# Two graph layers on one core: the last window sums reach their node tiles by selection matrices

### What does this kernel compute?

```python
h = jnp.maximum(_layernorm(x, axis=-1), 0.0)
x = x + _L0_gnn_ref(h, node_vec1, src, dst, edge_attr_4, edge_attr_12, ...)
h = jnp.maximum(_layernorm(x, axis=-1), 0.0)
x = x + _L1_gnn_ref(h, src, dst, edge_attr_64, edge_attr_4, ...)
return x
# within a layer:
h_s, h_v = _irreps_linear(s_in, v_in, lin1_w0, lin1_w1)
es = h_s[edge_src]
ev = h_v[edge_src]
...
agg = jax.ops.segment_sum(edge_x, edge_dst, num_segments=n)
```

### Which lines change?

For the last two node tiles, `t - 1` and `t`, the last two quads' sums no longer go through HBM. A selection matrix, 1 where a row of `sums` belongs to a row of the tile, is made in the setup (`sel`, `sel_last`); TensorE multiplies it by the sums, and VectorE adds the product from PSUM. What earlier quads stored is still loaded (`add_loaded`). The last aggregation moves ahead of the transposes of the group before; the second layer's first weight matmuls move behind the last tile; the last tile has its own small buffers, so that its normalization runs interleaved with that of the tile before; the last four tiles have row buffers of their own. `by_sup_f`, a buffer of the setup, moves into `Pr`. The cut diff:

```diff
+        sel = sb("sel", [P, 2 * TR])
+        sel_last = sb("sel_last", [WIN, TR])
+        sums_last = sb("sums_last", [WIN, F])
...
+                    pool.iota(row_i[:, :], [[1, 2 * TR]], base=TR * (NTILE - 2), channel_multiplier=0).then_inc(consts, 1)
...
+                def rows_of_last_sums(dve):
+                    dve.wait_ge(consts, 8)
+                    dve.tensor_copy(row_f[:, :], row_i[:, :])
+                    g0 = QUAD * (NQUAD - 2)
+                    for j in range(QUAD):
+                        rows = slice(j * WIN, (j + 1) * WIN)
+                        dve.scalar_tensor_tensor(out=sum_row[rows, 0:1], in0=base_f[rows, g0 + j:g0 + j + 1], scalar=float(-NPAD - j * WIN), in1=g_dead[rows, :], op0=ALU.add, op1=ALU.add)
+                    dve.scalar_tensor_tensor(out=sum_row[0:WIN, 1:2], in0=base_f[0:WIN, NSUP - 1:NSUP], scalar=float(-NPAD), in1=g_dead[0:WIN, :], op0=ALU.add, op1=ALU.add).then_inc(d_chain, 1)
+                def select_last_sums(dve):
+                    dve.wait_ge(d_chain, 8)
+                    dve.tensor_scalar(sel[:, :], row_f[:, :], sum_row[:, 0:1], None, ALU.is_equal)
+                    dve.tensor_scalar(sel_last[:, :], row_f[0:WIN, TR:2 * TR], sum_row[0:WIN, 1:2], None, ALU.is_equal)
-                vector_late = [output_weights_0, output_weights_1, smallest_dst, largest_dst, window_check]
+                vector_late = [output_weights_0, output_weights_1, smallest_dst, largest_dst, window_check, rows_of_last_sums, select_last_sums]
...
                                 load_sums(last - 2)
-                                starts = [first_row(NQUAD - 2, j) for j in range(QUAD)] + [first_row(NQUAD - 1, j) for j in range(LAST)]
-                                for j in range(QUAD):
-                                    store_sums(NQUAD - 2, j, starts[j])
-                                for j in range(LAST):
-                                    store_sums(NQUAD - 1, j, starts[QUAD + j])
-                                windows_stored(last - 1)
+                                load_sums(last)
                                 load_sums(last - 1)
-                                windows_stored(last)
-                                load_sums(last)
                                 then()
...
+                            def output_last():
+                                pe.wait_ge(e.tr_done, NSUP)
+                                output_matmuls(L, slice(0, LAST)).then_inc(e.sum_ps, 1)
+                            def select_sums(t, rows, of, start, stop):
+                                return nc.tensor.matmul(selected_ps(t), rows, of, start=start, stop=stop)
...
                                 last, t = NSUP - 1, NTILE - 1
-                                transposes(last - 1, (last - 1) % 2)
-                                if n == 0:
-                                    node_transposes(t - 3, last)
+                                if n == 0:
                                     pe.wait_ge(n_row, t - 3)
                                 aggregate(NQUAD - 1, 0)
+                                transposes(last - 1, (last - 1) % 2)
+                                if n == 0:
+                                    node_transposes(t - 3, last)
                                 output(NQUAD - 2)
+                                pe.wait_ge(e.sum_done, NQUAD - 1)
+                                select_sums(t - 1, sel[:, 0:TR], sums[:, :], True, True).then_inc(sel_ps, 1)
                                 transposes(last, last % 2, NQUAD - 1)
-                                output(NQUAD - 1)
+                                select_sums(t, sel[:, TR:2 * TR], sums[:, :], True, False)
+                                output_last()
                                 if n == 0:
                                     node_project(t - 3, NSUP)
-                                    for u in (t - 2, t - 1):
+                                pe.wait_ge(e.sum_done, NQUAD)
+                                select_sums(t, sel_last[:, :], sums_last[:, :], False, True).then_inc(sel_ps, 1)
+                                if n == 0:
+                                    for u in range(t - 2, t + 1):
                                         tile(u, NSUP)
                                 then()
-                                if n == 0:
-                                    tile(t, NSUP)
...
                                 act.wait_ge(n_proj, t + 1)
-                                wait_for(act, e.tile_out, 16 * t)
-                                wait_for(act, n_skip, t)
-                                act.activation(n_rows[:, :], node_projected(), ACT.Copy).then_inc(n_row, 1)
+                                if not row_slot(t):
+                                    wait_for(act, e.tile_out, 16 * t)
+                                    wait_for(act, n_skip, t)
+                                act.activation(n_rows[row_slot(t)][:, :], node_projected(), ACT.Copy).then_inc(n_row, 1)
...
+                                if n == 0:
+                                    node_norm(t - 3)
                                 transposed(NQUAD - 2, QUAD - 1)
-                                if n == 0:
-                                    node_norm(t - 3)
+                                pack(last, last % 2)
+                                if n == 0:
                                     node_transposed_out(t - 3)
-                                pack(last, last % 2)
                                 window_sums(NQUAD - 2)
                                 transposed(NQUAD - 1, 0)
-                                window_sums(NQUAD - 1)
+                                if n == 0:
+                                    node_norm(t - 2)
+                                window_sums_last()
                                 if n == 0:
                                     node_row(t - 3)
                                     for u in range(t - 2, t + 1):
-                                        node_norm(u)
                                         node_transposed_out(u)
+                                        if u < t:
+                                            node_norm(u + 1)
                                         node_row(u)
...
+                            def add_selected(t):
+                                x_t = x1_tile(t)
+                                dve.wait_ge(e.half_added, 2 * t - (NTILE - 2) + 2)
+                                dve.wait_ge(sel_ps, 2 * n + t - (NTILE - 3))
+                                if n == 0:
+                                    last = dve.scalar_tensor_tensor(out=x_t, in0=selected_ps(t), scalar=z1[:, t:t + 1], in1=x_t, op0=ALU.mult, op1=ALU.add)
+                                else:
+                                    last = dve.tensor_tensor(x_t, selected_ps(t), x_t, ALU.add)
+                                last.then_inc(e.added, 1)
...
                                     node_scales(t - 2)
+                                    add_loaded(t - 1)
+                                    add_selected(t - 1)
+                                    node_stats(t - 1)
+                                    add_loaded(t)
+                                    node_moments(t - 1)
+                                    for k in range(NEWTON // 2):
+                                        node_rstd(t - 1, k)
+                                    add_selected(t)
+                                    node_stats(t)
...
                                 else:
                                     multiply(NQUAD - 1, 0)
-                                    for u in range(t - 2, t + 1):
-                                        for h in range(2):
-                                            add_half(u, h)
+                                    for h in range(2):
+                                        add_half(t - 2, h)
+                                    add_loaded(t - 1)
+                                    add_loaded(t)
+                                    add_selected(t - 1)
+                                    add_selected(t)
```

More of the change, by code:

```diff
@@ L314, in first_phase @@
                 by_sup = tmp("by_sup", [FG, QUAD * SUP], I32)
-                by_sup_f = tmp("by_sup_f", [FG, QUAD, SUP])
+                by_sup_f = Pr[0:FG, :, :, :].rearrange("p b c w -> p (b c w)")[:, 0:QUAD * SUP].rearrange("p (q e) -> p q e", q=QUAD)
                 b_i = tmp("b_i", [FG, 3, QUAD], I32)
@@ L326, in first_phase @@
                 z69 = tmp("z69", [NTILE, TR])
+                row_i = tmp("row_i", [P, 2 * TR], I32)
+                row_f = tmp("row_f", [P, 2 * TR])
+                sum_row = tmp("sum_row", [P, 2])
                 w12r = tmp("w12r", [NEF, RN])
@@ L789, in main_phase @@
             n_row, n_skip = sem("n_row"), sem("n_skip")
+            n_last, sel_ps = sem("n_last"), sem("sel_ps")
             ZERO1 = 16 * (NTILE + 2)
@@ L804, in slot, with row_slot, selected_ps @@
```

(117 more changed lines are left out.)

2 lines of the change are left out of this document (removed).

### What does the profiler show before the change?

The page is one execution under the profiler, slowest core; times in us unless marked ns, Lnnn a source line. Parts: engine busy times, 40 slices in busy tenths (PEclk is TensorE's granted clock), DMA queues, the critical chain, the costliest instruction groups (busy, mean ns, idle before and its releaser), DMA issues.

```text
span 2243.5 us, 77386 instructions
## 1 busy us (share of the span) xinstructions
PE 2068.4 (92%) x20430; PEld 1473.5 (66%) x20430; DVE 1543.7 (69%) x5108; ACT 1279.7 (57%) x6723; POOL 1611.5 (72%) x1719
## 2 busy tenths in 40 slices
PE   7889999999999999999988999999999999999997
PEld 5666666666666666667655666666666666666665
DVE  4367777777777777777756677667666766676674
ACT  5555556555655555565544565556555555555564
POOL 4277777777777777777737777777777777777774
PEclk9999999999999999999978999999999999999999
DMA  8444444444444444444423444444444444444443
GB/s 238 132 127 132 127 125 132 131 127 126 132 130 126 127 133 129 121 132 131 126 75 90 106 109 112 109 105 110 111 107 107 111 108 106 110 111 108 106 111 80
DMA packets 247100, 267.85 MB, mean 119 GB/s; under 512 B 73648, under 2 KB 209257, under 8 KB 246927
## 3 DMA queue, kind: packets, MB, share of 16 engines
q0 software_dynamic: 82976, 147.77, 26.5%
q1 hardware_dynamic: 143304, 107.46, 16.7%
q10 hardware_dynamic: 20775, 12.08, 1.9%
HBM read 219.44 MB, written 47.64 MB: 119 GB/s over the span
## 4 chain that ended last, share of the span: by engine, by line
PE 68%; issue 10%; DMA 7%; POOL 5%; DVE 3%; SPq 2%; ACT 1%; DVEq 0%; ACTq 0%; POOLq 0%
PE aps L841 23%; PE wps L819 12%; PE wps L821 8%; PE tps L867 7%; PE tps L1164 5%; POOL G L1084 5%; PE hps L814 4%; DMA G<-table,idx 3%; DVE Pr L828 2%; PE tps L868 2%; PE tps L1166 2%; PE aps L1190 2%; DMA accin<-acc 2%; DMA acc<-sums 1%; PE aps L1189 1%
## 5 line engine op out<-in xcount | busy, mean ns | idle before, releaser
L1084 POOL DMA_INDIRECT G<-table,idx x1662 | 1574.4, 947 | 560.4 <-issue 459.0
L841 PE MATMUL aps<-Pr,S 128*32 128x160 f32 (+1 forms) x13296 | 703.6, 334 | 42.9 <-DVE Pr L828 27.3
L841 PEld LDWEIGHTS aps<-Pr,S 128*32 128x32 f32 x13296 | 442.9, 110 | 228.3 <-issue 156.6
L828 DVE TENSOR_TENSOR Pr<-wps,G 128x288 f32<-128x288 f32 x1385 | 549.5, 446 | 0.0
L1481 DVE TENSOR_TENSOR wps<-wps,meta_sb 128x96 f32<-128x96 f32 x552 | 144.8, 262 | 406.0 <-PE wps L821 203.2
L821 PE MATMUL wps<-tp_sb,query 64*128 64x224 f32 x1662 | 390.6, 368 | 0.0
L1315 ACT ACTIVATE agg_sb<-aps 128x64 f32<-128x64 f32 x554 | 122.1, 220 | 414.1 <-PE aps L841 388.8
L1487 DVE TENSOR_TENSOR S<-wps,meta_sb 128x384 f32<-128x384 f32 x552 | 307.0, 556 | 67.7 <-DVE wps L1481 46.9
L830 DVE TENSOR_TENSOR Pr<-wps,G 128x384 f32<-128x384 f32 x554 | 303.3, 547 | 58.3 <-DMA G<-table,idx 42.6
L821 PEld LDWEIGHTS wps<-tp_sb,query 64*128 64x128 f32 x1662 | 290.8, 187 | 62.7 <-issue 59.8
L846 ACT ACTIVATE agg_sb<-aps 32x32 f32<-32x32 f32 x1662 | 312.9, 188 | 19.4
(11 more groups left out here) (152 smaller groups left out, 1849.9 us busy)
## 6 DMA issues: line engine op xcount, KB each, us to landing
query<-query_t SPq DMA_DIRECT2D x139, 192.0 KB
G<-table,idx POOLq DMA_INDIRECT x1662
rad<-split_d SPq DMA_DIRECT2D x417, 54.0 KB
accin<-acc SPq DMA_DIRECT2D x138, 113.8 KB
acc<-sums SPq DMA_DIRECT2D x554, 20.0 KB
acc<-zero POOLq DMA_DIRECT2D x20, 400.0 KB, 4.9
acc<-zero ACTq DMA_DIRECT2D x69, 113.8 KB
split_d<-rad_p SPq DMA_DIRECT2D x70, 108.0 KB
```

Source lines behind the costliest of these rows:

```text
L828: return dve.tensor_tensor(out_p[:, :, col:col + 3 * V1].rearrange("p c (d v) -> p c d v", d=3), w[:, :, w_col:w_col + V1].unsqueeze(2).br ...
L841: return nc.tensor.matmul(out_ap, s_ap, p_ap[:, cols], start=start, stop=stop, tile_position=tile)
L1084: pool.indirect_dma_start(out=G[:, j, c, :], out_offset=None, in_=table[n][:, :], in_offset=bass.IndirectOffsetOnAxis(ap=idx[:, j, c:c + 1 ...
```

### How fast was the old version?

| | |
|---|---|
| time, median of 3 | 2251.17 us (2250.86 to 2262.45) |
| profiled execution | 2245.58 us, its span 2243.5 us |
| TensorE matmul busy | 2068.4 us, 92% |
| VectorE, ScalarE, GpSimd busy | 1543.7, 1279.7, 1611.5 us |
| chain that ended last | PE 68%, issue 10%, DMA 7%, POOL 5%, DVE 3% |

### What did the forecast say?

The prediction took TensorE to bound nearly the whole span, with waits setting the end of each layer. It summed 8 + 4.5 - 1 = 11.5 us saved, so 2239.7 us, range 2233 to 2246 us.

### What happened to the run time?

Change in run time: -0.96%.

The changed kernel takes 2230.46 us (median of 7 runs, 2225.52 to 2240.33), the kernel before 2252.43 us in the same comparison (7 runs): ratio 0.9904, 95% interval 0.9877 to 0.9932. That is 21.6 us less, between 15.3 and 27.7 us.

A forecast was written before the change was run, and what follows sets the result against it.

The forecast's parts named there:

- The first layer's end: The drain between the layers: last row store near 1174, 6.5 us earlier at the low clock, perhaps 8 us if partly faster.
- the price of the output matmuls: At the end of the first layer: two output groups of about 3.3 us each at the low clock.
- the selections: At the end of the first layer: three selections of some 0.5 us, bringing the last sums to VectorE near 1164.
- three tiles of 2.6 us: At the first layer's end, after the last sums reach VectorE: three tiles of about 2.6 us each end near 1172.
- The interleaved roots: At the first layer's end: most of one serial normalization on VectorE is taken away; no separate size given.
- The second layer's end: Two store waits, another store and a load leave the chain, against a selection of about 0.4 us: 4.5 us earlier.
- The setup: Before the layers: eight small VectorE operations are added, costing about 1 us if exposed.
- What bounds the loops: In the body of both layers: TensorE bounds the kernel over nearly all of its span, and the change leaves it untouched.

### Why the prediction came out too small

The main cause: the last sums no longer make the trip into HBM and back at the two places where nothing else can run. With the stores and loads put back in both layers, and all else as changed, the first layer's end takes 24.7 us in place of 19.6 us and the second's 19.7 us in place of 13.1 us, 11.8 us together; the kernel then takes 2245.58 us, a ratio of 0.9978 (0.9959 to 0.9996) to the kernel before in place of 0.9904 (0.9877 to 0.9932). All parts of the change together shrink the two ends by 17.3 us of the 21.6 us measured: counted from the last but one aggregation of a layer, the first from 31.1 to 19.6 us, the second from 18.8 to 13.1 us.

The direction and the places were right: the prediction put the gain at the two ends, and no gain shows elsewhere that can be told from none. Its sum was 8 + 4.5 - 1 = 11.5 us, and its range of 2233 to 2246 us did not hold 2230.46 us. Term by term:

- **The first layer's end, 8 us forecast, 11.6 us measured.** The step that failed is the price of the output matmuls. It took both groups at the low clock, about 3.3 us each; in the changed kernel they took 1.35 + 0.48 and 1.27 + 0.39 us, at a granted clock of 1.00 (2.4 GHz):

```profile
1163.00:1168.00 5.00, 4.44 (x26) 2.96 (x26) 3.88 (x18) 2.59 (x13) 0.00 (x0) 1.00 0.39 105
```

  (us, busy us of PE, PEld, DVE, ACT and POOL with counts, granted clock, DMA share, GB/s.) The last sums were forecast to reach VectorE 14.7 us after the last but one aggregation (1164 - 1149.34) and reached it after 9.9 us (1169.92 - 1160.00). Of these 4.8 us the two groups give 3.1 us (6.6 - 3.5); their start (3.4 us after that aggregation) and the selections (1.4 us) came as forecast, and the other 1.6 us lie in some 3 us for which the forecast names no operation. Forecast at the low clock was 6.5 us; the 8 us in the sum were its allowance for a part at the faster speed, and the clock gave back more. From VectorE to the last row store it took 7.9 us, where three tiles of 2.6 us had been forecast: the length was right, but it was made of 2.3 us of addition and normalization, two tiles and a copy, and the third tile ran beside them.
- **What the 11.6 us are made of.** Put back one at a time into the changed kernel: the trip through HBM costs 5.2 us, the second layer's weight matmuls ahead of the last tile 2.2 us (one run), the old place of the last aggregation 1.6 us. That is 9.0 us. The other 2.6 us were not isolated, but the rows of the kernel before name two places:

```profile
1153.45 1.34 PE aps L841 x24
...
1157.23 0.83 PE tps L868 x2
...
1167.77 1.80 issue
```

  The first is the clock: with the old drains it fell to 0.50, the last aggregation took 1.34 us and the first output group 2.43 + 0.83 us, against 1.02 us and 1.35 + 0.48 us in the kernel with the trip put back alone. That is 1.8 us. The second is the one row buffer: for 1.80 us the copy of a tile's rows waits, and the normalized values of the next tile wait behind it on ScalarE from 1169.18 us, when VectorE had them ready, to 1169.90 us. Buffers of their own could give back these 0.7 us. Both figures are estimates from the traces; neither was tried alone.
- **The interleaved roots.** The prediction took most of one normalization on VectorE off the path. With the roots one after the other the ratio is 0.9914 (0.9893 to 0.9934), the same within what can be measured. In that run's trace each tile's shift, the last value of its normalization, is ready 1.8 us or more before TensorE takes the tile, so these operations are hidden behind the matmuls of the tile ahead; there the clock was low, and at the full clock this is not shown. In the changed kernel the interleaving even ties the last tile but one to the last tile's sums: its shift comes at 1171.44 us, where its own sums had been added by 1166.64 us.
- **The second layer's end, 4.5 us forecast, 5.7 us measured.** The mechanism was as told: in the old rows a store wait of 2.38 us, a store of 1.41 us and a load of 2.15 us; in the new ones two selections of 0.51 and 0.52 us. From the start of the output matmuls to the last addition it is 11.5 us before and 6.6 us after, 4.9 us less. The other 0.8 us lie ahead of them, where the last aggregation ran at the low clock before and at the full one after, which no step of the prediction holds:

```profile
2226.33 2.72 PE aps L841 x18
...
2226.08 1.50 PE aps L877 x18
```

  The Trainium skill, in "DMA: Bandwidth & Descriptors", section "Anatomy of one DMA — SWDGE (gpsimd) path", gives a DMA a fixed cost of about 2.0 us, mostly the wait until the write is confirmed. That path is GpSimd's, and these transfers are SyncE's; the 20 KB stores in the chains here took 1.39 to 2.98 us, the shortest of them less than that cost.
- **The setup, 1 us forecast.** Not exposed: with the setup's additions alone the first radial load comes at 104.94 us, against 106.20 us before, and the time is 0.9986 of the time before (0.9968 to 1.0004).
- **What bounds the loops.** The prediction said TensorE, by its 92%. The rows say the gathers of GpSimd: in the second layer of the kernel before the 831 gathers start from 1180.46 to 2219.85 us, 1.25 us apart and never more than 1.41 us, where one takes 0.95 us and the issue between them 0.30 us. They pause for nothing, and 1039.4 us of the loop's 1041.4 us are theirs. This entered no term, since both ends lie behind the last gather.

The 11.6 us depend on where the count starts. From the first layer's last gather to the second layer's first it is 34.7 us before and 26.6 us after, only 8.1 us less, because in the second trace TensorE was further behind that gather when it began the last but one aggregation (7.1 us, against 3.6 us). In the kernel with the new drain in the first layer alone it was 3.6 us behind as well, and this stretch took 23.2 us, 11.5 us less than before.

With 17.3 us the time would have been 2252.43 - 17.3 = 2235.1 us, inside the range. The interval of the measured gain, 15.3 to 27.7 us, holds that; the 4.3 us between it and the median stay open, and it took both, the ends' 5.8 us above the forecast and these 4.3 us, to leave the range. The loops of the eight traces can't settle them: the first loop takes 1043.1 us in the kernel before and 1045.7 to 1054.5 us in all others, among them the kernel with unchanged drains (1046.5 us), whose median time is not longer. That the setup's moved buffers make the loops faster is neither shown nor excluded: with the additions alone the kernel was 3.2 us faster (0.9 us slower to 7.2 us faster), and with the trip put back, which keeps them, it was 5.0 us faster by the ratio, where its two ends alone give 5.5 us.

### What carries over to other kernels?

At the end of a stage, where no other work is left, follow the last value and count every trip through memory on its way: a small matmul by a selection matrix (about 0.5 us here) replaced a store, its wait and a load (about 5 us). When such a trip goes, look at what it hid, in this case the next layer's matmuls standing ahead of the last tile (2.2 us). Price a chain of matmuls at both clocks, as the rows show them: here that was 3.3 or 1.8 us for a group. Compare executions by the stretch that was changed, not by their spans: here the spans differed by 5 us, the stretches by 17 us.

### What did the runs show of the hardware?

The granted clock at the first layer's end is not settled by the order of the matmuls alone. With the old drains it fell to 0.50 (1.2 GHz) just as the output matmuls began, as this window of the kernel before shows:

```profile
1154.00:1159.00 5.00, 4.56 (x24) 3.09 (x16) 0.90 (x5) 1.21 (x6) 0.00 (x0) 0.50 0.01 3
```

With the old order of the last aggregation in the changed kernel, and the same 4.1 us between the last two aggregations, it stayed at 1.00. In the run with the roots one after the other, where TensorE waited for the last gather, it fell again, after a window in which TensorE was busy for 1.46 of 5 us, and the way from the last aggregation to the next gather became 22.7 us in place of 18.0 us; the roots' order may have a part in that. At the second layer's end the clock is as little settled by the order: with the old one the last aggregation took 2.72 us at the low clock in three kernels, the one before among them, and 1.43 us at the full clock in the kernel with the new drain in the first layer alone; with the new order it took 1.50 us at the full clock in the changed kernel and 2.65 us at the low one with the trip put back. The Trainium skill, in "TensorE: Matmul & The Clock Gate", section "Part 1: The HAM clock gate (the "warmup" mystery)", says that the engine is throttled by default and that activity releases it; the windows of that run agree with that. Why the clock held in one of two like sequences and not in the other stays open.

Runs of one kernel spread by 15 us (2225.52 to 2240.33). In the eight traces, one of each kernel, the first loop takes 1043.1 to 1054.5 us with the same instructions, the second 1041.1 to 1043.0 us. Of the first loop's difference a part is in the gathers, 1038.8 to 1046.1 us from the first to the last, and a part in how far TensorE is behind the last of them, about 1 to 7.3 us.
